# All three tap rows of the convolution ahead of the rows-and-logits matmuls, and both s ahead of the copy of the rows

## The chip, the cores and the metric

The kernel runs on one core of a Trainium2 chip. The metric is the device time of one execution in microseconds (us); the time before is the median of three runs. The profiled execution is one more execution, with the hardware profiler on.

## What is computed

A block of two layers on x of 16 images, 128 channels, 40 by 40 pixels. First layer, per pixel normalised over channels (`_ln_c`), with the sum added to x:

```
y = silu(conv2d(x, W_cv1, b_cv1))
a, m = (y[:, :c], y[:, c:])
...
exp_out = jax.vmap(lambda we, be: silu(conv2d(m, we, be)))(W_exp, b_exp)
moe = jnp.einsum('be,ebchw->bchw', gate, exp_out)
out = silu(conv2d(jnp.concatenate([a, m, moe], axis=1), W_cv2, b_cv2))
```

The gate picks 2 of 4 experts (3 by 3 convolutions of 64 channels) per image from the mean of m. Second layer: each pixel is a token of 128 numbers; after a normalisation a router picks 2 of 8 expert networks (128 to 512 to 128, GELU) for each token, and their weighted sum is added to the token.

## The kernel before, in words

The work has two parts, one after the other. The first part (to about 518 us) is the convolution layer together with the routing of the tokens; the second part is the expert networks over tiles of 512 tokens. The change is in the first part alone.

The first part goes over eight pairs of images (i = 0 to 7), and in each pair over five groups of 640 pixels (g = 0 to 4): 40 steps, called (i,g) here. Each engine runs its own list of instructions in the order in which the source writes it, and semaphores hold it where it needs another engine's result. Nothing reorders the steps.

In step (i,g) TensorE (PE) runs, in this order: `conv` with dy = 0 and dy = 1 (the first two of three tap rows of the 3 by 3 convolution; each tap row is 6 matmuls, which the trace shows as 12, on 64 rows of the array); in some steps `rank` (place 1); `rows_and_logits` of the group before (five matmuls, ten in the trace, that turn z into token rows in the bank psT); `conv` with dy = 2; up to step (1,1) a `spread` (five transposes into psT as well, which must not start before ScalarE has copied the rows out, `x1_sb`); at g = 3 the `router` of the next pair; `cv2` half 0, two `cv1` halves of a later group, `cv2` half 1. At g = 1 a step ends with `rank` (place 0): two small matmuls that wait for `cnt`, which VectorE makes.

ScalarE (ACT) runs in a step: `norm2` (normalises token rows, 5 or 10 instructions, in some steps), `x1_rows` (L860, the copy of psT into the token rows xr; here called the copy), `s_act` twice (L896, SiLU of the convolution, needs all three tap rows), `z_act`, `y_act` twice, `z_act`. `cv2` needs s.

VectorE (DVE) runs in a step: `residual` (z plus x, which `rows_and_logits` of the next step waits for), then `tiles2` (L1180, statistics of the rows that the copy made), `normed`, and at certain groups the token work. For a pair i that work is one long run of small instructions: the copy of the rows of (i,4), done in step (i+1,0); `tiles2`; `normed`; the statistics of the pair (L1030 to L1046); the residual of (i+1,0); `choose` (L1210 to L1233), which ends in `cnt`; then PE's `rank` at the end of step (i+1,1). It is called the token chain here. For pair 7 it is cut in four parts.

GpSimd (POOL) sends the token rows to memory (L580) as soon as their places are known, and between the rows of pair 0 and those of pair 1 it splits half of the expert weights. The copy of pair i+2 waits until the rows of pair i have left xr (`scat`).

Of the kernel before, what the change touches and what calls it, by code (L numbers as in the profile page):

```python
# [82 lines left out]
def build(nc, x, xc, wcv1, bcv1, wr, br, wexp, bexp, wcv2, bcv2, wg, bg, wffn, out):  # L83
    ctx = ExitStack()
    with ctx:
# [190 lines left out]
        def ahead(i, u, g, n):  # L276

            k = (g + n) // NG
            return i + k, (u + k) % 2, (g + n) % NG

        def is_pair(i):
            return 0 <= i < NP
# [5 lines left out]
        def parts(i):  # L288
            return LAST if i == NP - 1 else PARTS if i == NP - 2 else WHOLE

        def routed(i, p):

            return sum(len(parts(j)) for j in range(i)) + p
# [19 lines left out]
        def when(i, p):  # L313

            if i == NP - 1:
                at = parts(i)[p][1]
                last = p == len(parts(i)) - 1
                return {"chain": (at, 1), "choose": (at, 2), "rank": (at, 0) if last else (at + 1, 1),
                        "number": (at + 1, 0)}
            if i == NP - 2 and p == 0:  # L320
                return {"chain": (4, 0), "choose": (4, 1), "rank": (5, 0), "number": (6, 0)}
            return {"chain": (5, 1), "choose": (6, 0), "rank": (6, 0), "number": (7, 0)}

        def due(what, i, u, g, place=None):

            found = []
            for j, v, k in ((i, u, g), (i - 1, 1 - u, g + NG)):
                if is_pair(j):
                    for p in range(len(parts(j))):
                        at, where = when(j, p)[what]  # L330
                        if at == k and (place is None or where == place):
                            found.append((j, v, p))
            return found
# [24 lines left out]
        def wait(eng, sm, value):  # L358

            if not isinstance(value, int) or value > 0:  # L360
                eng.wait_ge(sm, value)
# [260 lines left out]
        def _(pe):  # L622
            def mm(o, l, r, start, stop):
                return pe.matmul(o, l, r, start=start, stop=stop)  # L624
# [16 lines left out]
            def turn_scales(i, u):  # L641
                pe.wait_ge(nb1_ok, i)
                wait(pe, std_ok, i - SPREAD)
                pe.transpose(turned, rs[:, 1, u, 0:TP], ident[:, :]).then_inc(turned_ok, 1)
# [9 lines left out]
            def router(i):  # L654
                pe.wait_ge(pool_ok, i + 1)
                for k in range(2):
                    last = mm(psR[:, k, :], poolb[:, k, :], wr_s[:, :], True, True)
                last.then_inc(rlog_ok, 1)

            def conv(i, u, g, dy):  # L660

                if g == 0 and dy == 0:
                    pe.wait_ge(wc_in[u], 64 * (i // 2 + 1))
                if dy == 0:
                    wait(pe, s_ok, i * NC + 2 * g)
                r0 = g * CR + dy
                for dx in range(3):
                    for im in range(2):
                        half = slice(im * CH, (im + 1) * CH)
                        last = mm(psM[:, 1 + im, 0:CT], wcur[half, u, 3 * dy + dx, :],  # L670
                                  yp[half, u, im, r0:r0 + CR, dx:dx + HW], dy == 0 and dx == 0, dy == 2 and dx == 2)
                if dy == 2:
                    last.then_inc(conv_ok, 1)
# [18 lines left out]
            def rows_and_logits(i, g):  # L692
                pe.wait_ge(x1_ok, i * NG + g + 1)
                for t in range(TG):
                    last = mm(psT[:, t * FS:t * FS + FW], z[:, t * 128:(t + 1) * 128], wf[:, :], True, True)
                last.then_inc(zT_ok, 1)

            def rank(i, u, p):

                pe.wait_ge(cnt_ok, routed(i, p) + 1)  # L700
                n, own = tiles_of(i, p), cnt[:, 0, ZERO:, :]
                mm(ranks[:, 0:n + 1, :], before[:, :], own[:, 1:n + 2, :], True, False)
                if n > TG:
                    last = mm(ranks[:, 0:n + 1, :], ones[:, :], cnt[:, 2 - len(shifts(n)) % 2, ZERO:ZERO + n + 1, :],
                              False, True)
                else:
                    for d in range(n, 1, -1):
                        pe.matmul(ranks[:, d:n + 1, :], ones[:, :], own[:, 1:n + 2 - d, :], start=False, stop=False,
                                  skip_group_check=True)
                    last = mm(ranks[:, 0:n + 1, :], ones[:, :], own[:, 0:n + 1, :], False, True)  # L710
                last.then_inc(rank_ok, 1)

            def step(i, u, g):
                i1, u1, g1 = ahead(i, u, g, -1)
                ia, ua, ga = ahead(i, u, g, LEAD)
                ib, ub, gb = ahead(i, u, g, LEAD + 1)
                if is_pair(i):
                    conv(i, u, g, 0)
                    conv(i, u, g, 1)
                for part in due("rank", i, u, g, 1):  # L720
                    rank(*part)
                if is_pair(i1):
                    pe.wait_ge(xn_ok, min(i * NG + g + LEAD + 1, SPREAD * NG))
                    wait(pe, x1_sb, i1 * NG + g1)
                    if g == 2 and SPREAD <= i + 2 < NP:
                        pe.wait_ge(std_ok, i + 2 - SPREAD + 1)
                    rows_and_logits(i1, g1)
                    if g == 1 and SPREAD <= i + 2 < NP:
                        turn_scales(i + 2, u)
                if is_pair(i):  # L730
                    conv(i, u, g, 2)
                if ib < SPREAD:
                    wait(pe, x1_sb, i * NG + g)
                    if g == 1 and SPREAD <= i + 2 < NP:
                        pe.wait_ge(std_ok, i + 2 - SPREAD + 1)
                    spread(ib, ub, gb)
                if g == 3 and is_pair(i + 1):
                    router(i + 1)
                if is_pair(i):
                    cv2(i, u, g, 0)  # L740
                for im in range(2):
                    if is_pair(ia):
                        cv1(ia, ua, ga, im)
                if is_pair(i):
                    cv2(i, u, g, 1)
                for part in due("rank", i, u, g, 0):
                    rank(*part)
# [106 lines left out]
        def _(act):  # L854
# [9 lines left out]
            def norm2(i, u, g):  # L864
                for p, (a, b) in enumerate(parts(i)):
                    if a <= g < b:
                        act.wait_ge(nb2_ok, routed(i, p) + 1)
                act.wait_ge(x1_sb, i * NG + g + 1)
                for t in range(g * TG, (g + 1) * TG):
                    ins = act.activation(xr[:, u, t, XN:XN + C], xr[:, u, t, X1:X1 + C], ACT.Identity,  # L870
                                         scale=rs2[:, 1, t:t + 1], bias=rs2[:, 3, t:t + 1])
                ins.then_inc(xr_act, 1)
# [18 lines left out]
            def s_act(i, u, g, im):  # L891
                if g == 0 and im == 0:
                    act.wait_ge(gates_ok, i + 1)
                act.wait_ge(conv_ok, i * NG + g + 1)
                wait(act, cv2_ok, i * NC + 2 * g + im - 1)
                act.activation(s[:, im, :], psM[:, 1 + im, 0:CT], ACT.Silu, bias=bcur[:, u, im:im + 1]  # L896
                               ).then_inc(s_ok, 1)
# [13 lines left out]
            def step(i, u, g):  # L911
                i1, u1, g1 = ahead(i, u, g, -1)
                ia, ua, ga = ahead(i, u, g, LEAD)
                if g == 4 and is_pair(i + 1):
                    r_tanh(i + 1)
                for part in due("number", i, u, g):
                    g_tanh(*part)
                for group in norms(i, u, g):
                    norm2(*group)
                if is_pair(i1):  # L920
                    x1_rows(i1, u1, g1)
                if g == 1 and SPREAD <= i + 2 < NP:
                    scale_rows(i + 2)
                if is_pair(i):
                    s_act(i, u, g, 0)
                    s_act(i, u, g, 1)
                    z_act(i, g, 0)
                for im in range(2):
                    if is_pair(ia):
                        y_act(ia, ua, 2 * ga + im)  # L930
                if is_pair(i):
                    z_act(i, g, 1)
# [559 lines left out]
```

## Time and profile before

| what | value |
|---|---|
| median of three runs | 1297.11 us (1296.44 to 1301.54) |
| the profiled execution: its own time | 1302.97 us |
| its span, first to last instruction | 1301.2 us |
| mean granted TensorE clock | 0.953 |
| PE busy (matmul) | 1182.4 us, 91% |
| DVE / ACT / POOL busy | 898.1 us, 69% / 763.0 us, 59% / 773.1 us, 59% |

A share is taken over the whole span, in which the two parts have different limits; an engine's idle time counts only where another waits for it. In the trace an instruction that waits is followed by its idle time and what ended it, in brackets.

### The profile page before, as it was taken

What the parts mean: (1) busy time and instruction counts of PE and PEld (TensorE: products, weight loads), DVE (VectorE), ACT (ScalarE), POOL (GpSimd) and SP (SyncE); (2) the same over time, 40 slices, a digit from 0 to 9 for tenths busy, and PEclk for the clock granted to TensorE, in tenths of its full rate; (3) what the DMA queues carried; (4) which work ended last, traced back from release to release, by engine and by line L of the source; (5) the groups of instructions that cost most, each with busy time, mean ns of one, the idle gap of its engine ahead of it and who ended that gap; (6) DMA issues with size and microseconds to landing.
All of it is one profiled execution on the core that took longest, in us unless ns stands there. A gap on an engine that the chain in (4) does not pass through costs nothing.

```text
span 1301.2 us, 22409 instructions
## 1 busy us (share of the span) xinstructions
PE 1182.4 (91%) x6104; PEld 894.3 (69%) x6104; DVE 898.1 (69%) x2317; ACT 763.0 (59%) x1373; POOL 773.1 (59%) x863
## 2 busy tenths in 40 slices
PE   6699999799999982699999999995899999999994
PEld 5466656466666651588888888884688888888883
DVE  6557576466746767487777777775577777777773
ACT  2135555446556442477777777773577777777772
POOL 0242643776373566077666667767176667666676
PEclk8799999899999995899999999998899999999997
DMA  5754557454341222675858888983796665346770
GB/s 212 259 183 155 170 196 226 140 183 154 111 148 49 95 95 100 260 246 182 294 166 295 293 289 300 324 301 114 257 336 246 238 206 168 122 141 232 281 252 12
DMA packets 92321, 261.22 MB, mean 201 GB/s; under 512 B 37654, under 2 KB 38046, under 8 KB 82518
## 3 DMA queue, kind: packets, MB, share of 16 engines
q1 hardware_dynamic: 59878, 181.12, 42.0%
q0 software_dynamic: 31360, 79.01, 16.6%
q8 instruction: 33, 0.54, 0.2%
q14 instruction: 42, 0.34, 0.1%
q10 hardware_dynamic: 1008, 0.21, 0.1%
HBM read 221.05 MB, written 89.18 MB: 238 GB/s over the span
## 4 chain that ended last, share of the span: by engine, by line
PE 75%; DVE 9%; DMA 5%; POOL 5%; issue 3%; ACT 2%; SPq 0%; DVEq 0%; ACTq 0%; POOLq 0%
PE psM L624 39%; PE psT L624 15%; PE psG L624 13%; PE psK L834 4%; PE psT L811 4%; DMA w_raw<-wffn 3%; POOL first_rows L580 2%; POOL w_raw L549 1%; DVE st L1054 1%; DMA first_rows<-xr,idx 1%; PE psT L637 1%; DMA xt<-x 1%; DVE hl L1420 1%; ACT xr L870 1%; POOL second_rows L603 0%
## 5 line engine op out<-in xcount | busy, mean ns | idle before, releaser
L976 ACT ACTIVATE h<-psM,wset 128x512 f32<-128x512 f32 x448 | 295.7, 686 | 203.6 <-PE psM L624 202.8
L624 PE MATMUL psM<-xh,wset 128*128 128x512 f32 x896 | 365.3, 409 | 4.9 <-DVE xl L1408 4.9
L1420 DVE TENSOR_TENSOR hl<-h,hh 128x1024 fp32r<-128x1024 f32 x224 | 274.5, 1225 | 113.8 <-ACT hh L982 108.9
L603 POOL DMA_INDIRECT second_rows<-xg x224 | 246.2, 1099 | 106.4 <-issue 71.2
L607 POOL DMA_INDIRECT out<-xg x224 | 240.2, 1072 | 108.3 <-issue 71.9
L580 POOL DMA_INDIRECT first_rows<-xr,idx x200 | 201.1, 1005 | 140.1 <-issue 72.0
L624 PE MATMUL psM<-yp,wcur 64*128 64x320 f32 x1440 | 222.5, 450 | 9.6 <-DMA wcur<-wexp 9.6
L624 PEld LDWEIGHTS psM<-xh,wset 128*128 128x128 f32 x896 | 169.8, 190 | 42.4 <-DVE xl L1408 6.5
L624 PEld LDWEIGHTS psM<-yp,wcur 64*128 64x128 f32 x1440 | 135.8, 191 | 77.5 <-issue 31.9
L624 PE MATMUL psT<-hh,wset 128*128 128x512 f32 x448 | 181.9, 407 | 2.1 <-DVE hl L1420 2.1
L624 PE MATMUL psG<-hh,wset 128*128 128x512 f32 x448 | 181.6, 405 | 0.0
L624 PE MATMUL psM<-xl,wset 128*128 128x512 f32 x448 | 177.9, 397 | 0.0
L1416 DVE CAST hh<-h 128x1024 fp32r<-128x1024 f32 x112 | 94.6, 845 | 64.8 <-ACT h L976 62.7
L1427 DVE SCALAR_TENSOR_TENSOR xg<-psK,xg 128x128 f32<-128x128 f32 x448 | 125.2, 343 | 5.0 <-PE psK L834 5.0
L982 ACT ACTIVATE hh<-h 128x1024 fp32r<-128x1024 f32 x112 | 118.7, 1060 | 3.6
L1180 DVE BATCH_NORM_STATS2 st<-xr 128x6 f32<-128x128 f32 x200 | 42.6, 280 | 88.6 <-ACT xr L860 87.7
L811 PE MATMUL psT<-ident,xg 128*128 128x128 f32 x448 | 68.6, 276 | 34.3 <-DMA xg<-first_rows 17.7
L624 PEld LDWEIGHTS psT<-hh,wset 128*128 128x128 f32 x448 | 84.2, 188 | 20.9 <-DVE hl L1420 3.5
L624 PEld LDWEIGHTS psG<-hh,wset 128*128 128x128 f32 x448 | 84.3, 188 | 17.7
L624 PEld LDWEIGHTS psM<-xl,wset 128*128 128x128 f32 x448 | 85.5, 191 | 15.2
L860 ACT ACTIVATE xr<-psT 128x680 f32<-128x680 f32 x40 | 29.5, 737 | 108.4 <-PE psT L624 95.0
L811 PEld LDWEIGHTS psT<-ident,xg 128*128 128x128 f32 x448 | 56.6, 143 | 49.9 <-issue 18.2
(181 smaller groups left out, 1687.6 us busy)
## 6 DMA issues: line engine op xcount, KB each, us to landing
wset<-w_split SPq DMA_DIRECT2D x112, 1026.5 KB
xg<-first_rows SPq DMA_DIRECT2D x56, 520.0 KB, 4.7
xg<-second_rows SPq DMA_DIRECT2D x56, 520.0 KB, 3.8
x0T<-xc SPq DMA_DIRECT2D x40, 320.0 KB, 4.6
xt<-x SPq DMA_DIRECT2D x7, 1600.0 KB, 9.7
scale<-scales SPq DMA_DIRECT2D x25, 320.0 KB, 4.1
first_rows<-blank SPq DMA_DIRECT2D x9, 520.0 KB, 2.9
second_rows<-blank SPq DMA_DIRECT2D x9, 520.0 KB, 7.1
```

The costliest lines, as they stand in the source:

```text
L580: pool.indirect_dma_start(rows[0], bass.IndirectOffsetOnAxis(ap=idx[:, u, t:t + 1], axis=0), xr[:, u, t, 0:ROWW], None).then_inc(scat[u][g ...
L603: pool.indirect_dma_start(rows[1], bass.IndirectOffsetOnAxis(ap=where, axis=0), xg[:, t.x, j, :], None, bounds_check=ROWS - 1, oob_is_err= ...
L607: pool.indirect_dma_start(out, bass.IndirectOffsetOnAxis(ap=where, axis=0), xg[:, t.x, j, X1:X1 + C], None, bounds_check=T - 1, oob_is_err ...
L624: return pe.matmul(o, l, r, start=start, stop=stop)
L811: last = pe.transpose(psX[:, j * 128:(j + 1) * 128], xg[:, t.x, j, XN:XN + C], ident[:, :])
L834: last = pe.transpose(psO[:, j * 128:(j + 1) * 128], yT[:, j * 128:(j + 1) * 128], ident[:, :])
L976: act.activation(h[:, c, :], psM[:, c, :], ACT.Gelu, bias=bias(t, c)).then_inc(h_ok, 1)
L982: act.activation(hh[:, t.two, 2:4, :], h[:, 2:4, :], ACT.Copy).then_inc(ha_ok, 1)
L1180: ins = dve.bn_stats(st2[:, t, :], xr[:, u, t, X1:X1 + C])
L1416: dve.tensor_copy(hh[:, t.two, 0:2, :], h[:, 0:2, :]).then_inc(hd_ok, 1)
L1420: dve.tensor_tensor(hl[:, t.two, a:a + 2, :], h[:, a:a + 2, :], hh[:, t.two, a:a + 2, :].bitcast(F32), ALU.subtract).then_inc(hl_ok, 1)
L1427: dve.scalar_tensor_tensor(row, psK[:, j * C:(j + 1) * C], xg[:, t.x, j, 2 + f:3 + f], row, ALU.mult, ALU.add).then_inc(yo_ok, 1)
```

## The change

In `step` of PE the third tap row moves up to the first two, ahead of `rank` (place 1) and `rows_and_logits`. In `step` of ACT both `s_act` move ahead of the copy and of `scale_rows`. No instruction is added or removed; DVE, POOL and SP have the same order as before.

```diff
@@ step of TensorE
                 if is_pair(i):
                     conv(i, u, g, 0)
                     conv(i, u, g, 1)
+                    conv(i, u, g, 2)
                 for part in due("rank", i, u, g, 1):
                     rank(*part)
...
                     if g == 1 and SPREAD <= i + 2 < NP:
                         turn_scales(i + 2, u)
-                if is_pair(i):
-                    conv(i, u, g, 2)
                 if ib < SPREAD:
@@ step of ScalarE
                 for group in norms(i, u, g):
                     norm2(*group)
+                if is_pair(i):
+                    s_act(i, u, g, 0)
+                    s_act(i, u, g, 1)
                 if is_pair(i1):
                     x1_rows(i1, u1, g1)
                 if g == 1 and SPREAD <= i + 2 < NP:
                     scale_rows(i + 2)
                 if is_pair(i):
-                    s_act(i, u, g, 0)
-                    s_act(i, u, g, 1)
                     z_act(i, g, 0)
```

PE in a step up to (1,1): `psM<-yp,wcur` is the convolution (here 6 matmuls a tap row), `psT<-wf,z` the rows, `psT<-ident,rs` the spread, `psM<-yp,wcv_s` the first matmul of `cv2`.

```order
 L624 MATMUL psM<-s,wmoe 128x320
-L624 MATMUL psM<-yp,wcur 128x320 x12
-L624 MATMUL psT<-wf,z 128x136 x5
-L624 MATMUL psM<-yp,wcur 128x320 x6
+L624 MATMUL psM<-yp,wcur 128x320 x18
+L624 MATMUL psT<-wf,z 128x136 x5
 L637 MATMUL psT<-ident,rs 128x128 x5
 L624 MATMUL psM<-yp,wcv_s 128x320
```

The spread stood behind the third tap row and now stands directly behind the rows.

PE after the change, from a step with g = 1 to the next; `psK<-cnt` is `rank`, `psT<-ident,rs` of 25 rows the turn of the scales.

```order
262 L624 MATMUL psM<-yp,wcur 128x320 x18
263 L624 MATMUL psT<-wf,z 128x136 x5
264 L644 MATMUL psT<-ident,rs 25x128
265 L624 MATMUL psM<-yp,wcv_s 128x320
266 L624 MATMUL psM<-s,wmoe 128x320
267 L624 MATMUL psM<-xnT,wcv_c 128x320
268 L624 MATMUL psG<-xnT,wcv_c 128x320
269 L624 MATMUL psM<-yp,wcv_s 128x320
270 L624 MATMUL psM<-s,wmoe 128x320
271 L624 MATMUL psK<-cnt,before 128x416
272 L624 MATMUL psK<-cnt,ones 128x416
273 L624 MATMUL psM<-yp,wcur 128x320 x18
```

The rows stand behind 18 matmuls of the convolution, where they stood behind 12; `rank` still ends the step.

ACT in the same step, after the change (its lines are one lower there than before): L869 is `norm2`, L895 `s_act`, L859 the copy, L908 `scale_rows`.

```order
205 L869 ACTIVATE xr<-xr,rs 128x128 x5
206 L895 ACTIVATE s<-psM,bcur 128x320 x2
207 L859 ACTIVATE xr<-psT 128x5x136
208 L908 ACTIVATE std_rows<-psT 25x128
209 L902 ACTIVATE z<-psM,bcv_s 128x320
```

Both s stood between `scale_rows` and `z_act`; now they stand between `norm2` and the copy.

## Rows read from the trace of the kernel before

**Rows 1.** Timeline of PE, steps (4,1) to (4,2): start us, us, engine line, operation.

```profile
292.11 1.43 PE L624 MATMUL psT<-wf,z 128*128 128x136 f32 x10
293.37 0.27 PE L644 MATMUL psT<-ident,rs 128*25 128x128 f32 x1
...
298.35 0.70 PE L624 MATMUL psM<-s,wmoe 128*128 128x320 f32 x2
...
299.63 3.50 PE L624 MATMUL psM<-yp,wcur 64*128 64x320 f32 x24
303.06 1.43 PE L624 MATMUL psT<-wf,z 128*128 128x136 f32 x10
304.42 1.89 PE L624 MATMUL psM<-yp,wcur 64*128 64x320 f32 x12
306.23 0.81 PE L624 MATMUL psM<-yp,wcv_s 128*128 128x320 f32 x2
306.93 0.81 PE L624 MATMUL psM<-s,wmoe 128*128 128x320 f32 x2
307.57 0.70 PE L624 MATMUL psM<-xnT,wcv_c 128*128 128x320 f32 x2
308.11 0.70 PE L624 MATMUL psG<-xnT,wcv_c 128*128 128x320 f32 x2
```

**Rows 2.** Chain that ended last in 247 to 300 us: start us, us, what.

```profile
281.94 1.37 PE psT L624 x10
283.33 0.75 ACT xr L860
...
298.75 0.38 DVE cnt L1233
...
299.17 0.53 PE psK L624 x2
```

**Rows 3.** Timeline of PE, step (2,1) to (2,2).

```profile
181.83 0.53 PE L624 MATMUL psK<-cnt,before 128*128 128x416 bf16 x1 [2.16 <-DVE cnt L1233]
...
182.63 4.79 PE L624 MATMUL psM<-yp,wcur 64*128 64x320 f32 x24
```

**Rows 4.** Stretch behind that wait, by windows: busy by engine, granted clock (PEclk), DMA.

```profile
182.00:185.00 3.00, 3.00 (x12) 1.60 (x12) 2.97 (x7) 3.00 (x9) 2.00 (x2) 0.50 0.01 3
```

**Rows 5.** Timeline of PE, steps (0,1) and (1,0).

```profile
65.15 1.98 PE L624 MATMUL psT<-wf,z 128*128 128x136 f32 x10 [2.15 <-DVE z L1174]
...
69.93 0.76 PE L637 MATMUL psT<-ident,rs 128*128 128x128 f32 x5
...
105.88 3.50 PE L624 MATMUL psM<-yp,wcur 64*128 64x320 f32 x24
...
112.49 0.76 PE L637 MATMUL psT<-ident,rs 128*128 128x128 f32 x5
```

**Rows 6.** Timeline of ACT and PE, end of step (3,1).

```profile
240.68 0.74 ACT L860 ACTIVATE xr<-psT 128x680 f32<-128x680 f32 x1 [12.27 <-DMA first_rows<-xr,idx]
...
241.47 0.91 ACT L896 ACTIVATE s<-psM,bcur 128x320 f32<-128x320 f32 x2
...
242.03 1.44 PE L624 MATMUL psM<-s,wmoe 128*128 128x320 f32 x2 [9.49 <-ACT s L896]
...
245.39 1.27 PE L624 MATMUL psM<-yp,wcv_s 128*128 128x320 f32 x2
...
247.57 3.50 PE L624 MATMUL psM<-yp,wcur 64*128 64x320 f32 x24
```

**Rows 7.** Timeline of the tail, DVE and ACT, then POOL.

```profile
459.89 1.07 DVE L1180 BATCH_NORM_STATS2 st<-xr 128x6 f32<-128x128 f32 x5 [2.54 <-ACT xr L860]
...
488.34 0.92 ACT L896 ACTIVATE s<-psM,bcur 128x320 f32<-128x320 f32 x2
488.47 0.68 DVE L1180 BATCH_NORM_STATS2 st<-xr 128x6 f32<-128x128 f32 x3 [4.42 <-ACT xr L860]
...
512.09 0.97 POOL L580 DMA_INDIRECT first_rows<-xr,idx  x1 [1.96 <-DVEq L1266]
```

## The prediction

> **What bounds the kernel now.** I read the timeline of TensorE step by step, then the chain that ended last, then the granted clock by windows, and last the places where an engine stands idle before an instruction that another waits for. The second part of the kernel has the same order in both versions and starts when the first part's last token rows are in memory, so only the first part's end counts.
>
> In a full step TensorE's groups follow each other with no wait named before them, from 299.63 to 308.11 [rows 1]. It looks as if TensorE set the pace. The chain says otherwise for two steps of every pair [rows 2]: the rows end at 281.94 + 1.37, ScalarE's copy starts at 283.33, VectorE's token chain runs behind it without a break, its last `cnt` instruction starts at 298.75, and `rank` follows at 299.17, where TensorE, whose last matmul pair before it began at 298.35 and takes 0.54 of its time [rows 1], has already waited some 0.3 us. From the start of the copy to `rank` is 15.84 us. So the path per pair is: `rank`, three steps of TensorE (g = 2, 3, 4), the part of step g = 0 up to the copy, and these 15.84 us. TensorE's own two steps are about as long; a change that shortens the steps but starts the copy later works against itself.
>
> Besides, the path is cut once. At 240.68 ScalarE starts a copy that had waited for POOL's row transfers, and TensorE stood idle 9.49 us behind the s queued after that copy [rows 6]. What TensorE gains or loses between pair 0's routing and there is lost in this wait; only what moves POOL's own start counts.
>
> **What the change does to a step.** All from [rows 1]. Twelve convolution matmuls more in one run cost 3.43 - 1.81 = 1.62 (24 take 303.06 - 299.63, 12 take 306.23 - 304.42), so joining them saves 0.19. The rows take 1.36 up to a convolution and 1.26 up to a full-array matmul (292.11 to 293.37): 0.10 saved. `cv2` spends 0.70 and 0.64 on its first two pairs, where a pair takes 0.54 (307.57 to 308.11); with s made under the rows both should take 0.54: 0.26 saved. A plain step becomes 0.55 shorter, one with the router (which today covers the wait for s) about 0.4. The copy, though, starts 1.62 later in its step, as its rows stand behind 18 matmuls. The two s (0.91, [rows 6]) fit under the rows' 1.26 and do not hold it up further, except where named below. The moved matmuls and activations issue no transfer; the third tap row passes `rank` (place 1) in pair 7 only, where `cnt` is waited for anyway. Behind the s that now wait for all tap rows stand the copy, `scale_rows` and z, and behind the copy waits VectorE.
>
> The Trainium skill (TensorEngine Tiling, Key Properties) says that changing the tiling mode drains TensorE; the convolution uses half the array's rows and the others all of them, and the trace's 0.1 to 0.2 at such a change agrees. By that rule alone, two changes fewer a step, the kernel gets faster: that is the first rival.
>
> **The sum, in order of time.**
>
> *Start, +0.4.* Up to step (1,1) a spread stands behind the rows and must wait for the copy, which the third tap row covers today. It starts 6.61 into its step (105.88 to 112.49, [rows 5]); after, 5.05 + 1.4 + 0.75 + some 0.1 for two wake-ups = 7.3: 0.7 later in (0,2) to (1,0), and a little more in (1,1), which also waits for `scale_rows`. Against that, in (0,1) the rows wait 2.15 for a residual until 65.15 and the spread starts at 69.93 [rows 5]; the third tap row now runs inside that wait, and the spread can start at 65.15 + 1.4 + 0.75 + 0.05 = 67.35, 2.5 earlier. So (1,0) starts 2.5 - 3 x 0.7 = 0.4 earlier. Its token chain starts 0.7 (the spread's delay) to 1.6 (the copy's) later in the step; I take 0.8, as the spread is what VectorE waits for last there. POOL starts 0.4 later.
>
> *The wait at 240.68, -2.0.* Copy and `scale_rows` end their turn 0.79 after the copy's start (241.47), then z takes some 0.55, and `cv2` half 1 starts at +1.4; it and `rank` take 2.18 at that clock (245.39 to 247.57). The next step starts at +3.6 to +4.0 instead of +6.89 [rows 6]: -3.0, for s, half 0 and both `cv1` are done before the wait. But TensorE resumes at half clock, and has done less by the time it rises; some 2 us of the next step then run at half speed: +1.0.
>
> *Pairs 3 to 5, +5.1.* Along the path above, each pair gains 0.55 + 0.4 + 0.55 = 1.5 in three steps and loses 1.62 at the copy: +0.1. TensorE reaches `rank` two shortened steps earlier (1.1), `cnt` comes 1.6 later, so its wait grows from 0.3 to about 3 us. What follows such a wait is seen once: after 2.16 us idle at 181.83 [rows 3] the granted clock is 0.50, the lower level of 1.2 GHz, from 182 to 185 [rows 4]; `rank` takes 0.80 up to the convolution instead of 0.46 (299.17 to 299.63), and 24 convolution matmuls 4.79 instead of 3.50: 1.6 us. I take +0.1 + 1.6 for each of (4,1), (5,1), (6,1). The bounds for the clock are 0 and 2 us each; I take the row, since these waits are longer than its wait.
>
> *Tail, +4.0.* In (7,2) VectorE has nothing else and waits 2.54 for the copy [rows 7]: +1.6. The `rank` before it gets a wait of the same kind as above, so that step too runs partly at the low clock: +1.6 (bounds 0 and 2). In (7,4) the copy follows 15 `norm2` on a full ScalarE, and VectorE waits 4.42 for it; both s (0.92, [rows 7]) now stand between: +0.8. POOL's last five transfers wait 1.96 for VectorE, so VectorE's delay reaches the end, and POOL's earlier ones, late by 1.6 to 3.2, stay about hidden.
>
> Sum: 0.4 - 2.0 + 5.1 + 4.0 = +7.5. The profiled execution's 1302.97 becomes 1310.5; it lay 5.9 above the median of the three runs, so the median 1297.11 becomes **1304.6**, slower by 0.6%. About 0.5% (6.5 us) is what a measurement of this kernel can tell from no change.
>
> **Rivals.** *TensorE sets the pace (faster).* Without the token chain, 15 steps from (3,2) to (6,1) would gain 12 x 0.55 + 3 x 0.4 = 7.8; with start and wait -1.6, tail +2.4: 1290. It decides if the chain from copy to `rank` had 2.7 us of slack; the 0.3 us wait at 299.17 says that it has none [rows 1, 2]. 0.08.
>
> *The clock does not fall after these waits.* Then four times 1.6 drop out: +1.1, 1298.2, no change to be measured. For it: one row of the fall, and when it comes may depend on more than the wait. Against: the new waits are longer. The Trainium skill (TensorE: Matmul & The Clock Gate, Why this matters for your kernels) advises to leave no long idle gap between bursts of matmuls, and a wait of 2.16 us is shorter than those it warns of; by its advice some of the new waits could pass unpunished, while the trace shows the fall after 2.16. 0.22.
>
> *The clock also falls in the start.* With the change each of the steps (0,2) to (1,0) holds a wait of about 0.9 for the copy. If those are enough, each may cost up to 1.6, and POOL starts up to 6.4 later: half of it gives 1307.8, all of it 1311. No row shows a fall after so short a wait. 0.12.
>
> The forecast itself has 0.55, with 1301 to 1309 for its own range; 0.03 for something else.
>
> **How the numbers follow.** The range runs from the case without the low clock, rounded down, to the start's worst case: 1297.5 to 1311. Slower by over 0.5%: four fifths of the forecast (0.45), the third rival (0.12) and a little: 0.58. Within 0.5%: the rest of the forecast, and the second rival: 0.34. Faster: 0.08.
>
> **What would show it.** Right: `rank` in (4,1), (5,1) and (6,1) with about 3 us idle before it, put down to VectorE's `cnt`; a granted clock of 0.5 just behind each; plain steps such as (4,3) to (4,4) shorter by 0.4 to 0.55; the copy about 6.5 into its step instead of 4.9; convolution runs of 36; `cv2`'s pairs evenly 0.54; the spread directly behind the copy; step (3,2) starting some 4 us after the copy that POOL releases. Wrong: `rank` waits under 1 us (the chain had slack, first rival), full clock behind a long wait (second), a clock of 0.5 in 75 to 115 us (third). The sum would also miss if a change from the rows to `cv2` is not free, if POOL's weight loads land otherwise, or if the next pair's convolution weights, fetched at the end of the now later router work, come too late for step (i+1,0).

## The result and the profile after

| | before | with the change |
|---|---|---|
| median of 20 runs each, same chip | 1298.91 us | 1306.78 us |
| range | 1296.44 to 1304.13 | 1298.96 to 1310.99 |
| ratio, 95% interval | 1 | 1.0052, 1.0036 to 1.0068 |
| profiled execution: time, span, mean granted clock | 1302.97, 1301.2, 0.953 | 1305.05, 1303.2, 0.947 |

The change makes the kernel slower by 0.5%. Timed again, in the run labelled e5 below, the ratio was 1.0060 (1.0037 to 1.0084).

**TensorE's steps are shorter, its wait for VectorE longer.** The timeline of TensorE with the change, end of (4,1) and step (4,2), and then the same places one pair later (they answer to [rows 1] and [rows 3]):

```profile
284.88 5.12 PE L624 MATMUL psM<-yp,wcur 64*128 64x320 f32 x36
289.92 1.43 PE L624 MATMUL psT<-wf,z 128*128 128x136 f32 x10
...
297.56 0.35 PE L624 MATMUL psK<-cnt,before 128*128 128x416 bf16 x1 [2.87 <-DVE cnt L1233]
...
298.02 6.81 PE L624 MATMUL psM<-yp,wcur 64*128 64x320 f32 x36
304.76 1.43 PE L624 MATMUL psT<-wf,z 128*128 128x136 f32 x10
306.02 0.70 PE L624 MATMUL psM<-yp,wcv_s 128*128 128x320 f32 x2
306.56 0.70 PE L624 MATMUL psM<-s,wmoe 128*128 128x320 f32 x2
...
351.28 0.35 PE L624 MATMUL psK<-cnt,before 128*128 128x416 bf16 x1 [2.76 <-DVE cnt L1233]
...
351.73 5.12 PE L624 MATMUL psM<-yp,wcur 64*128 64x320 f32 x36
...
361.37 5.12 PE L624 MATMUL psM<-yp,wcur 64*128 64x320 f32 x36
```

The convolution runs now have 36 matmuls and `cv2`'s pairs follow at 0.54 (306.02 to 306.56). A plain step takes 361.37 - 351.73 = 9.64 us, where one of before took 10.19 to 10.24. `rank` waits 2.87 and 2.76 us for VectorE's `cnt` (2.29 in (6,1)) instead of the 0.3 of [rows 1, 2]. Step (4,2), though, begins with 36 matmuls that take 6.81 instead of 5.12.

The windows behind `rank` of (4,1), (5,1) and (6,1) show why (columns: window, its length, busy by engine, granted clock, DMA share, GB/s); they answer to [rows 4]:

```profile
298.60:302.00 3.40, 3.40 (x16) 2.12 (x14) 3.30 (x8) 3.40 (x9) 0.00 (x0) 0.50 0.29 75
351.80:355.20 3.40, 3.40 (x27) 2.48 (x28) 3.33 (x9) 3.40 (x10) 0.00 (x0) 1.00 0.03 6
403.20:406.60 3.40, 3.40 (x27) 2.48 (x28) 3.33 (x10) 3.40 (x10) 0.00 (x0) 1.00 0.02 5
```

The clock fell behind the first of the three waits, and not behind the other two.

**The path from the copy to `rank`** in the chain that ended last (it answers to [rows 2]):

```profile
280.36 1.37 PE psT L624 x10
281.75 0.75 ACT xr L859
...
297.14 0.38 DVE cnt L1233
...
297.56 0.53 PE psK L624 x2
```

From the start of the copy to `rank` it is 297.56 - 281.75 = 15.81 us; it was 15.84. VectorE's chain has not changed its length; the copy only starts 281.75 - 275.24 = 6.51 into its step (275.24 is the start of (4,0)), as predicted.

**The other places.** TensorE in (0,1) and (1,0), against [rows 5]:

```profile
57.38 5.12 PE L624 MATMUL psM<-yp,wcur 64*128 64x320 f32 x36
63.04 1.40 PE L624 MATMUL psT<-wf,z 128*128 128x136 f32 x10 [0.54 <-DVE z L1174]
65.26 0.76 PE L637 MATMUL psT<-ident,rs 128*128 128x128 f32 x5 [0.83 <-ACT xr L859]
...
103.31 5.12 PE L624 MATMUL psM<-yp,wcur 64*128 64x320 f32 x36
...
110.61 0.76 PE L637 MATMUL psT<-ident,rs 128*128 128x128 f32 x5 [0.83 <-ACT xr L859]
```

The spread stands 7.3 into (1,0) (6.61 before) and waits 0.83 for the copy; in (0,1) it stands 7.88 into the step, where it was 10.43 (69.93 less that step's start, 59.50).

ScalarE, and then TensorE, at the wait for POOL's transfers, against [rows 6]:

```profile
240.03 0.74 ACT L859 ACTIVATE xr<-psT 128x680 f32<-128x680 f32 x1 [10.95 <-DMA first_rows<-xr,idx]
...
241.37 1.44 PE L624 MATMUL psM<-yp,wcv_s 128*128 128x320 f32 x2 [9.99 <-ACT z L902]
...
244.50 6.51 PE L624 MATMUL psM<-yp,wcur 64*128 64x320 f32 x36
```

The tail, VectorE, ScalarE and POOL, against [rows 7]:

```profile
460.65 1.07 DVE L1180 BATCH_NORM_STATS2 st<-xr 128x6 f32<-128x128 f32 x5 [3.98 <-ACT xr L859]
...
489.67 0.92 ACT L895 ACTIVATE s<-psM,bcur 128x320 f32<-128x320 f32 x2
490.49 0.72 ACT L859 ACTIVATE xr<-psT 128x680 f32<-128x680 f32 x1
...
491.24 1.06 DVE L1180 BATCH_NORM_STATS2 st<-xr 128x6 f32<-128x128 f32 x5 [5.24 <-ACT xr L859]
...
514.54 0.96 POOL L580 DMA_INDIRECT first_rows<-xr,idx  x1 [2.62 <-DVEq L1266]
```

VectorE's waits for the copy have grown from 2.54 to 3.98 in (7,2) and from 4.42 to 5.24 in (7,4), where both s now stand ahead of the copy, and POOL's last five transfers start 2.45 later in the trace (514.54 against 512.09). Counted from the start of (0,1), which this execution reached 2.12 sooner (57.38 against 59.50), they start 4.57 later. No step that the change touches comes before (0,1); over the profiles of all the kernels here (0,1) starts at 56.36 to 59.50.

### The profile page after: what moved, and what is told of

It is laid out like the page before. It is cut to its first block, busy times and chain, and to the rows that moved or that the text cites. A ratio compares the mean times of both kernels' runs of the same rounds, so it can differ in the third digit from the quotient of the medians.

```text
span 1303.2 us, 22409 instructions
## 1 busy us (share of the span) xinstructions
PE 1163.8 (89%) x6104; PEld 896.5 (69%) x6104; DVE 896.4 (69%) x2317; ACT 762.3 (58%) x1373; POOL 771.4 (59%) x863
## 4 chain that ended last, share of the span: by engine, by line
PE 72%; DVE 11%; POOL 5%; DMA 5%; issue 3%; ACT 2%; SPq 0%; DVEq 0%; ACTq 0%; POOLq 0%
PE psM L624 36%; PE psT L624 14%; PE psG L624 13%; PE psK L833 4%; PE psT L810 4%; DMA w_raw<-wffn 3%; POOL first_rows L580 3%; POOL w_raw L549 1%; ACT xr L859 1%; DVE st L1054 1%; DVE st L1180 1%; PE psT L637 1%; DMA first_rows<-xr,idx 1%; DVE cnt L1233 1%; ACT xr L869 1%
## 5 line engine op out<-in xcount | busy, mean ns | idle before, releaser
L607 POOL DMA_INDIRECT out<-xg x224 | 238.9, 1067 | 108.6 <-issue 72.3
L624 PE MATMUL psM<-yp,wcur 64*128 64x320 f32 x1440 | 212.1, 445 | 9.7 <-DMA wcur<-wexp 9.7
L624 PEld LDWEIGHTS psM<-yp,wcur 64*128 64x128 f32 x1440 | 138.9, 191 | 78.5 <-issue 29.5
L869 ACT ACTIVATE xr<-xr,rs 128x128 f32<-128x128 f32 x200 | 79.3, 480 | 21.8 <-DVE rs L1046 14.9
```

The lines of the kernel that those rows point to most:

```text
L607: pool.indirect_dma_start(out, bass.IndirectOffsetOnAxis(ap=where, axis=0), xg[:, t.x, j, X1:X1 + C], None, bounds_check=T - 1, oob_is_err ...
```

## The experiments

In all of them two functions choose for each step (i,g) between the old and the new order, one for TensorE and one for ScalarE; the diffs show what they return. Every run was made beside the kernel before on the same chip, in three groups: e1 to e4 on one chip, e5 to e8 on a second, e9 to e12 on the second again, later.

The theory: the copy is the head of VectorE's token chain and of the spread; starting it 1.6 us later costs what TensorE's shorter steps win, and the longer waits at `rank` bring the granted clock down now and then. The main rival: TensorE alone sets the pace and something else costs the time.

### Old order where the copy starts a token chain (e3, e12)

```
 def pe_first(i, g):      # act_first the same
-    return True
+    return not (g == 0 and 2 <= i < NP - 1)
```

> The change everywhere but in the steps (2,0) to (6,0), which have the old order on both engines; these are the steps in which the copy starts the token chain. Theory (the later copy in these steps made the wait at rank): the copy starts 1.6 us earlier again, rank in (4,1), (5,1) and (6,1) waits about 1 us instead of 3, the clock does not fall behind it, and a pair takes about 1.5 us less than before while the start, the wait for POOL's transfers and the tail stay as in the change: about -3 us against before, ratio 0.998. Rival (TensorE alone sets the pace): taking the change out of five steps gives back 0.55 us each, so +2.8 us against the change, ratio 1.007.

Measured: 1297.18 against 1301.47, ratio 0.9964 (0.9952 to 0.9977). TensorE at the end of (4,1) and (5,1):

```profile
295.17 0.35 PE L630 MATMUL psK<-cnt,before 128*128 128x416 bf16 x1 [0.64 <-DVE cnt L1245]
...
345.62 0.35 PE L630 MATMUL psK<-cnt,before 128*128 128x416 bf16 x1 [0.54 <-DVE cnt L1245]
```

Giving five steps of the change back made the kernel 0.9% faster than the change (0.9964 against 1.0052, not timed side by side), and faster than before, by 4.3 us where about 3 were expected. The wait at `rank` is down to 0.64, the clock stays at 1.0 behind it, and a pair takes 295.63 to 346.08 = 50.45 us between the starts of (4,2) and (5,2), where it was 299.63 to 351.53 = 51.90 before: the 1.5 expected. The rival, by which this would cost 2.8 us, is out. Once more, on the second chip:

> The kernel with the old order in the steps (2,0) to (6,0) alone once more, on the chip of the three runs beside it. Theory and rivals alike: as at first, ratio 0.996 to 0.997.

Measured: 1297.53 against 1299.05, ratio 0.9980 (0.9969 to 0.9991): faster than before again, by less than the first time.

### Unused matmuls in the wait (e4, and e8 beside the change itself, e5)

```
                 cv2(i, u, g, 1)
+            if g == 1 and 4 <= i < NP:
+                for _ in range(8 if i == NP - 1 else 14):
+                    mm(psM[:, 1, 0:CT], idle[:, 0:128], idle[:, :], True, True)
             for part in due("rank", i, u, g, 0):
```

> The change, with matmuls that nothing uses (14 in (4,1), (5,1) and (6,1), 8 in (7,1)) between cv2 half 1 and rank, in the time in which TensorE waits for cnt. Theory (part of the loss is the granted clock, which falls behind some of these waits): the granted clock stays at 1.0 behind rank in all four steps, the token chain is unchanged, and the time lies 1 to 2 us above before, ratio 1.001 to 1.002, with less spread between executions than the change. Rival (the later copy alone makes the loss and the clock adds nothing): as the change, ratio 1.005.

Measured: 1303.88 against 1301.47, ratio 1.0019 (1.0006 to 1.0033); the spread between executions, 1297.24 to 1306.01, is no smaller than the change's, so that part of the expectation missed. TensorE at the end of (4,1), and below it the window behind it:

```profile
293.04 2.46 PE L630 MATMUL psM<-idle 128*128 128x320 f32 x14
296.31 0.35 PE L630 MATMUL psK<-cnt,before 128*128 128x416 bf16 x1 [0.81 <-DVE cnt L1248]
```

```profile
296.80:300.20 3.40, 3.40 (x27) 2.48 (x28) 3.33 (x9) 3.40 (x9) 0.17 (x1) 1.00 0.16 51
```

`cnt` comes no earlier, but TensorE is busy until 0.81 before it, and the clock stays at 1.0. e4 and the change had not been timed side by side, so both ran again, on one chip:

> The change once more, unaltered, on the chip of the three runs beside it. Theory and rivals alike: as at first, ratio 1.005. Theory on the low clock (it falls behind some of the waits at rank, and not in every execution): its times spread over several us, the longer ones with the lower mean granted clock. Rival (the clock falls behind the same waits each time): the times lie together within 2 us.

> The kernel with the unused matmuls ahead of rank once more, now on the same chip as the change. Theory (the clock behind the waits at rank is part of the loss): 2 to 5 us less than the change on this chip, ratio 1.001 to 1.003. Rival (the first comparison was between two chips, and the clock adds nothing): the same ratio as the change, 1.005.

Measured: the change 1306.29, ratio 1.0060 (1.0037 to 1.0084), its times 1302.85 to 1310.40; with the unused matmuls 1303.27, ratio 1.0028 (1.0013 to 1.0044). The medians lie 3.0 us apart, within the 2 to 5 of the theory; the intervals overlap a little (1.0037 to 1.0044), so the times alone do not settle it. The profiles below agree with them. Of e5's expectations the rival, times within 2 us, is out. But the longer times go with a mean clock that is hardly lower (0.946 to 0.948 over all six), and with the unused matmuls the times spread as much (1299.21 to 1306.29), as they do in the kernel before (1296.04 to 1304.24). So the spread does not need these falls, and the theory's reason for it is not shown.

How often does the clock fall there? In the profiles of the four kernels that have the new order in these steps and no unused matmuls (the change, e5, e6, e7), `rank` waits 2.83 to 3.02 in (4,1), 2.74 to 2.76 in (5,1) and 2.29 in (6,1); the clock fell behind it 4, 1 and 1 times of 4 (in e5 and e7 at (4,1) already 0.4 to 0.7 us before the wait ended). The step behind a fall took 10.70 to 12.27 us instead of 9.64, so a fall cost 1.06 to 2.63, four of the six times about 1.69; together 10.4 us in four executions, 2.6 in each, near the 3.0 of the medians. Equal waits went both ways. With the change, in (5,1), 2.76 us were followed by full clock (351.28 to 361.37 above). In e7, at the same place, 2.74 us were followed by the lower level; its timeline of TensorE, and below it the window:

```profile
339.67 0.35 PE L630 MATMUL psK<-cnt,before 128*128 128x416 bf16 x1 [2.74 <-DVE cnt L1245]
...
340.13 6.80 PE L630 MATMUL psM<-yp,wcur 64*128 64x320 f32 x36
```

```profile
340.10:343.50 3.40, 3.40 (x15) 2.22 (x16) 3.33 (x10) 3.40 (x10) 0.00 (x0) 0.51 0.04 5
```

In the profiles of e1, e3 and e9 to e12, where the wait was at most 0.91, it fell in none of 18 places, and in none of the six with unused matmuls (e4, e8). At `rank` of (7,1) a wait of 2.65 was followed by a fall in e10 and, at the same length, by none in e12.

### Each half of the change alone (e1, e2)

```
 e1:  pe_first -> True     act_first -> False
 e2:  pe_first -> False    act_first -> True
```

> TensorE's part of the change alone: all three tap rows ahead of the rows and logits, while ScalarE keeps its old order (copy of the rows, scale_rows, then both s). Theory (the copy starts the token chain, whose later start costs a longer wait at rank, and the granted clock sometimes falls behind that wait): the copy is late as in the change (+1.6 us per pair), and both s now come behind it, so that cv2 half 0 waits some 0.9 us in each step; a plain step takes about 10.5 us instead of 9.63 in the change and 10.19 before. The gain of 2.0 at the wait for POOL's transfers is gone as well. About +9 us against before, ratio 1.007, up to 1.012 where the clock falls. Rival (TensorE alone sets the pace, the later copy is hidden): +0.3 us in each of some 15 steps less the spread's part, about +4 us, ratio 1.003.

Measured: 1305.71 against 1301.47, ratio 1.0029 (1.0018 to 1.0040). By the number the rival's, but not by its mechanism. TensorE at the ends of (3,1) and (4,1):

```profile
237.29 0.81 PE L630 MATMUL psM<-s,wmoe 128*128 128x320 f32 x2 [0.89 <-ACT s L904]
...
240.98 0.35 PE L630 MATMUL psK<-cnt,before 128*128 128x416 bf16 x1 [0.73 <-DVE cnt L1245]
...
291.88 0.81 PE L630 MATMUL psM<-s,wmoe 128*128 128x320 f32 x2 [0.89 <-ACT s L904]
...
295.75 0.35 PE L630 MATMUL psK<-cnt,before 128*128 128x416 bf16 x1 [0.91 <-DVE cnt L1245]
```

Every step waits for s, 0.26 at g = 3, 0.70 at most others and 0.89 at g = 1, and pairs take some 54.8 us (241.44 to 296.21 between the starts of (3,2) and (4,2)) where it was 52.06: +2.7, near the theory's 1.6 and three steps at 0.3. Five steps of TensorE longer by 0.42 would make 2.1 of it without the chain, so what speaks for the chain is `rank`, which still waits, 0.73 and 0.91. But the wait for POOL's transfers is gone, where the theory had only its gain of 2.0 gone: (3,2) starts at 241.44, 6.1 earlier than before. TensorE, slower by 0.4 a step, comes there later, and POOL was done earlier. POOL's waits for its seven weight loads between pair 0's and pair 1's transfers, in us in total, times, longest; first before, then e1:

```profile
POOL w_hi L547 <- DMA w_raw<-wffn: 33.3, 7, 6.8
```

```profile
POOL w_hi L553 <- DMA w_raw<-wffn: 27.4, 7, 6.5
```

So e1 cannot tell theory and rival apart by its time; its waits at `rank` speak for the theory, weakly. With the change itself these waits add up to 33.7, as before.

> ScalarE's part of the change alone: both s ahead of the copy, while TensorE keeps its old order (the third tap row behind the rows and logits). Theory: s waits for the third tap row, so the copy waits for it too and starts about 2.7 us later in its step than before (1.8 of matmuls and 0.9 of s), 1 us later than in the change. The spread steps grow by about 1.8 us each and POOL starts about 8 us later; each pair's token chain starts 2.7 us later, at three pairs about +2.6 each; tail +3.5; -2.0 at the wait for POOL's transfers. About +20 us against before, ratio 1.016. Rival (TensorE alone sets the pace, the later copy is hidden): TensorE's groups keep their order and length, so only the later start of POOL shows: about +7 us, ratio 1.005.

Measured: 1334.26, ratio 1.0247 (1.0230 to 1.0264). ScalarE in (4,0), where its copy starts a token chain:

```profile
292.65 0.94 ACT L904 ACTIVATE s<-psM,bcur 128x320 f32<-128x320 f32 x2 [6.55 <-PE psM L630]
293.48 0.74 ACT L868 ACTIVATE xr<-psT 128x680 f32<-128x680 f32 x1
```

The copy starts 293.48 - 285.88 = 7.6 into its step, 2.7 later than before, as the theory said, and the loss is far from the rival's 7 us. Its size was missed: 33 us instead of 20. Up to (6,2) the sum held, 419.29 against 403.18, 16 us; pair 6 and the tail then cost another 15, where 3.5 was expected. From (7,2) to POOL's last transfer it took 72.3 us (63.07 before), 9.2 of these 15; there every step's copy, and with it VectorE, waits for the third tap row and both s, which would explain it, but was not tried by itself. The other 5.7 arise in pair 6.

### The start and the tail (e7, e6)

```
 e7:  return not ((0, 2) <= (i, g) <= (1, 1))
 e6:  return (i, g) < (NP - 1, 2)
```

> The change, with the old order on both engines in the steps (0,2) to (1,1), in which a spread stands behind the rows. Theory (there the spread waits for the later copy): these steps take 10.5 us instead of 11.2 again, and with the 2.5 us won in (0,1) POOL starts its first transfers 2.5 to 3 us earlier than in the change; as everything up to the wait for those transfers hangs on POOL's start, 2.5 to 3 us less than the change, ratio 1.003. Rival (POOL's round trips of weight loads, and not its start, set when the transfers are done): no less than the change, ratio 1.005.

Measured: 1302.61 against 1299.42, ratio 1.0028 (1.0011 to 1.0045), 3.7 us less than the change on the same chip, though the intervals overlap. TensorE in (1,0), then POOL's first transfer:

```profile
106.43 1.89 PE L630 MATMUL psM<-yp,wcur 64*128 64x320 f32 x12
108.24 0.76 PE L643 MATMUL psT<-ident,rs 128*128 128x128 f32 x5
...
129.08 1.06 POOL L586 DMA_INDIRECT first_rows<-xr,idx  x1 [20.58 <-DVEq L1278]
```

The spread no longer waits, and from the start of (0,1) to POOL's first transfer it is 129.08 - 57.80 = 71.28 us, against 131.50 - 57.38 = 74.12 with the change: 2.8 earlier, as expected.

The profiled execution of e7 was the fastest of its twelve, 1294.76, 7.9 below their median. In it POOL's loads came early, though from (1,2) on the order is the change's:

```profile
POOL w_hi L553 <- DMA w_raw<-wffn: 26.6, 7, 5.3
```

Counted from (0,1), (3,2) starts 10.6 earlier than with the change (234.31 - 57.80 against 244.50 - 57.38), 7.8 more than POOL's start explains, and that is about what this execution is below its median. So whether TensorE waits long for POOL's transfers seems to differ between executions of one kernel; this rests on one profiled execution.

> The change, with the old order on both engines in the last three convolution steps, (7,2), (7,3) and (7,4). Theory (the later copies there delay VectorE, and through it POOL's last transfers): from the start of (7,2) to POOL's last transfer as before, some 63 us instead of 66, so 2.5 to 3.3 us less than the change, ratio 1.003. Rival (the tail is longer because of what arrives late from pairs 5 and 6): no less than the change, ratio 1.005.

Measured: 1305.95, ratio 1.0036 (1.0012 to 1.0060): not told apart from the change's 1.0060. In the profile the expected 63 us from (7,2) to POOL's last transfer were 520.18 - 454.32 = 65.9, but behind `rank` of (7,1), which waited 2.66, the clock fell in that execution (454.3 to 457.7), and the copy of (7,2) came 6.5 into its step all the same. Its times run from 1296.02 at a mean clock of 0.952 to 1309.47 at 0.948. What the late copies of the tail cost stays open here.

### The parts that pay, together (e9, e10, e11)

```
 e9:   return (i, g) == (0, 1) or (i, g) >= (1, 2) and not (g == 0 and i < NP - 1)
 e10:  return (i, g) == (0, 1) or (i, g) >= (1, 2) and not (g == 0 and i < NP - 1) and (i, g) < (NP - 1, 2)
 e11:  return (i, g) == (0, 1) or (1, 2) <= (i, g) < (NP - 1, 0) and g > 0
```

> The old order in every step (i,0) up to (6,0) and in all steps from (0,2) to (1,1); the new order in (0,1), in (1,2) to (6,4) where no copy starts a token chain, and in pair 7. Theory (what was won in both places adds up): 2.5 to 3 us less than with the old order in (2,0) to (6,0) alone, ratio 0.994. Rival (an earlier start of POOL is lost in its round trips of weight loads or in the wait behind them): no less than that kernel, ratio 0.9965.

Measured: 1293.64 against 1299.05, ratio 0.9950 (0.9937 to 0.9963), 3.9 us less than e12 beside it, where 2.5 to 3 were expected: start and token chain add up.

> As the kernel with the old order in the steps (i,0) and at the start, and the old order in (7,2), (7,3) and (7,4) too. Theory (the copy is 1.6 us earlier in (7,2), and no s stands ahead of the copy in (7,4)): 1.5 to 2.5 us less than that kernel, ratio 0.9925. Rival (the last steps are late for another reason): the same as that kernel, ratio 0.994.

Measured: 1293.36, ratio 0.9946 (0.9926 to 0.9965): no difference from e9 that the timing shows; the 1.5 to 2.5 us were not found, though POOL's last transfer starts at 508.03 in its profile and at 510.62 in e9's.

> As that kernel, and the old order in (7,0) and (7,1) too, so that all of pair 7 has it. Theory (in pair 7 the pace is VectorE's; TensorE's shorter steps there only lengthen its wait at rank): within 1 us of the kernel with the old order in (7,2) to (7,4), with a shorter wait at rank in (7,1), ratio 0.9925. Rival (TensorE's steps count there): 1 us more, ratio 0.9935.

Measured: 1293.65, ratio 0.9948 (0.9929 to 0.9967). The time lies 0.3 us from e10's, as the theory said, but the rival's 1 us is less than the timing can tell. The wait at `rank` of (7,1) is gone (2.65 in e10), and TensorE waits for VectorE at the rows of (7,0) instead:

```profile
427.57 2.61 PE L630 MATMUL psT<-wf,z 128*128 128x136 f32 x10 [3.64 <-DVE z L1186]
```

In e10 these rows waited 1.86, with the change 2.09. All three kernels beat both the change and the kernel before, by 0.5% against the latter. e9 takes back the least: it has the old order where a copy starts a token chain or a spread follows, and the new one elsewhere, and also in (0,1), where the spread gains, and in (7,0).

## Why the prediction was right, and where it missed

The direction, the size (slower by 0.6% predicted, 0.52% measured) and the mechanism came out: `rank` waits of 2.3 to 2.9 us where about 3 were predicted, shorter plain steps, the copy 6.5 into its step, the spread directly behind it, no fall of the clock in the start. That the total hits is partly luck, though. In the profiled execution one gain came out smaller by 1.8 and two costs smaller by 1.4 and 3.1, which partly cancel and leave +4.57 of the +7.5; where the rest of the 7.9 between the medians arises, no profile shows. By stretches, from the profiles, as differences against the kernel before:

| stretch | predicted | the change | with unused matmuls (e4) |
|---|---|---|---|
| (0,1) to POOL's first transfer | +0.4 | +0.29 | +0.27 |
| from there to (3,2) | -3.0 | -1.24 | -1.52 |
| (3,2) to (6,2): 1.0 + 0.3 + two low clocks of 1.6 | +4.5 | +3.06 | +1.41 |
| (6,2) to POOL's last transfer: one low clock, and the tail | +5.6 | +2.46 | +1.96 |
| sum | +7.5 | +4.57 | +2.12 |

- **The low clock, mis-sized: "I take +0.1 + 1.6 for each of (4,1), (5,1), (6,1)".** The price of one fall was right: step (4,2) took 309.35 - 298.02 = 11.33 instead of 9.64, so 1.69, and the six falls seen cost 1.74 on the mean. But it fell behind 6 of 12 such waits and not behind all. The clock's part of the loss is about 3 us by the unused matmuls (2.6 by the falls in the profiles), where the sum had 4 x 1.6 = 6.4. What follows such a wait is "seen once", says the prediction; in the same trace it is seen three times, as the clock is 0.50 also behind the wait of 2.15 at 65.15 [rows 5] (65.8 to 69.2) and behind one of 2.01 at 437.40 (437.9 to 441.3). Even so the argument that "these waits are longer than its wait" did not hold: 2.76 went unpunished, 2.16 had not [rows 3, 4]. The second rival, that the clock does not fall, was half right. Its page of the Trainium skill (TensorE: Matmul & The Clock Gate, Why this matters for your kernels) advises to leave no long idle gaps between bursts of matmuls; the unused matmuls follow that, and no fall was seen behind them.
- **The chain, right.** Of the +3.06, 1.69 is the fall behind (4,1), and 1.40 is step (3,2), which ran partly at the low clock (11.03 instead of 9.63); 0.0 is left for three pairs, where 3 x 0.1 was predicted. With the unused matmuls, and so without a fall, step (3,2) is all that is left of the +1.41. Steps shorter by 0.55, 0.41 and 0.55, a copy later by 1.6: e3 shows both sides, as taking back the one in the (i,0) steps alone makes each pair 1.5 shorter.
- **The wait for POOL, too large a gain.** From the copy to (3,2) it now takes 4.47 (244.50 - 240.03) instead of 6.89: -2.42, not -3.0. The prediction took the 2.18 us for half 1 and `rank` as taken "at that clock", but in the trace of before the clock had risen at 246.7; wholly at the low clock they take 3.13 (241.37 to 244.50). And POOL's way from its first transfer to the release of the copy took 108.5 instead of 107.4 us, which had been taken as equal. Its loads were named as a risk; e1, e2 and e7 (27.4, 23.9 and 26.6 us of waits instead of 33.3) show how far they move. In e5, the change again, this stretch came out at -1.89, and in e6, which differs from the change only behind it, at -4.47: the range of the forecast had no term for that.
- **The start, right.** 2.55 won in (0,1), 0.70 lost in each of (0,2) to (1,0) (11.22 instead of 10.53 for a step), and e7 gives 2.8 back at POOL's start. The rows in (0,1) now wait 0.54, and the fall of the clock that stood behind their wait of 2.15 is gone.
- **The tail, the copies right, the wait at `rank` not, its worth not settled.** The copy of (7,2) stands 6.51 into its step instead of 4.90, VectorE's wait there grew by 1.44 (1.6 predicted), and the one in (7,4) by 0.82 (0.8). But `rank` of (7,1), for which "a wait of the same kind" was predicted, waits only 1.41, and the clock does not fall behind it. The +2.46 are near the 5.6 less two falls, but made up otherwise: -0.84 from (6,2) to (7,2), which the prediction did not have, and +3.30 behind it. e6 and e10 do not show the tail's part in the times.
- **A cost named but not priced:** convolution weights that come too late for (i+1,0). Among the waits between 190 and 430 us there is none for them before; with the change TensorE's weight loads wait 0.9 us for them in all, in e10, the worst case seen, 4.2:

```profile
PEld psM L630 <- DMA wcur<-wexp: 4.2, 3, 1.8
```

One execution's first part is 4.57 us longer from the start of (0,1), the medians differ by 7.9. The profiled execution of before lay 4.1 above its median, the other 1.7 below; between the two themselves lie only 2.1 (1305.05 against 1302.97), as the second reached (0,1) sooner. More falls behind `rank` in the executions that were not profiled need not be the reason: the median granted clock is 0.947 with the change, but the profiled execution, with its one fall, has 0.947 too. Where the rest arises stays open.

## What to carry to other kernels

- When work is put ahead of an instruction, ask who waits for that instruction on another engine: the new order saved 0.55 us in a plain step, and lost it where the copy that it held back was the head of a 15.8 us chain. The same order pays in the steps where the copy heads nothing (e9, 0.5% faster than before).
- A new wait on TensorE costs twice: itself, and sometimes the clock behind it. Price the second part as a chance, with a spread of its own, and look at several executions before taking it as certain.

## What the runs showed of the hardware that was not expected

- At `rank` of (4,1), (5,1) and (6,1) the granted clock fell behind 6 of 12 waits of 2.29 to 3.02 us, with equal waits on both sides (2.74 fell, 2.76 did not), and behind none of 18 waits of up to 0.91. In the kernel before it fell behind shorter ones, 2.01, 2.15 and 2.16. Whether it falls cannot be read from the length of the wait alone. A fall cost 1.06 to 2.63 us in the step behind it, mostly about 1.69.
- 14 matmuls that nothing uses, ahead of such a wait, kept the clock at 1.0 in all six places (e4, e8). The medians of e5 and e8 lie 3.0 us apart.
- POOL waited 33.3, 33.7, 27.4, 23.9 and 26.6 us in all for its seven weight loads (before, the change, e1, e2, e7), in kernels whose POOL instructions are the same. Where the waits were short, most or all of a wait of about 10 us on the path was gone. TensorE's steps were slower in e1 and in some places of e2, but not in e7, so slower steps are not needed for it; why the loads land sooner was not tried.
